# A 16-head softmax: the first eight heads exponentiated and summed one by one on ScalarE

### What is the reference?

```
q = l2norm((xn @ Wq) by head) * q_scale        # 16 heads of 64
k = l2norm([null_k, xn @ Wk]) * k_scale        # one key head for all
sim  = q @ k^T * 8 + position bias, then causal mask and key mask
attn = softmax(sim, axis=-1)
out  = layernorm((attn @ v) by head, joined, @ Wout) * g_out
z = out; twice: z = z + sum over the top 2 of 8 experts of w_e * swiglu_e(rmsnorm(z))
```

### What does the change do?

The low half's exponential becomes eight activations on ScalarE, one a head, each with the negated greatest of its head as bias and its sum accumulated by the same instruction (written to `c_sum`, announced by `c_total`). VectorE's subtraction and sum of the low half are gone, and its reduction of the low half writes the negated greatest. The high half is computed as before. Further, ScalarE's two weight roundings that stood between the two exponentials now stand behind both; VectorE's transpose of the low half now stands behind the high half's normalisation; and the semaphores that TensorE's dummy products wait for are others. The diff without the line that names the new semaphore:

```diff
@@ -473,20 +473,20 @@
             pe.matmul(ps[:, 1, 0:D], oT_b[:], att_at("wproj"), start=True, stop=False)
             pe.matmul(ps[:, 1, 0:D], pair_at("position"), pair_at("b_proj_row"), start=False, stop=True).then_inc(s["xb_mm"], 1)
 
-            pe.wait_ge(s["c_sub"], 1)
+            pe.wait_ge(s["c_max"], 1)
             warm(2, 6)
             pe.wait_ge(s["c_scaled"], 2)
             warm(2, 6)
             pe.wait_ge(s["c_biased"], 2)
             warm(2, 6)
-            pe.wait_ge(s["c_sum"], 1)
-            warm(2, 6)
             pe.wait_ge(s["c_max"], 2)
             warm(2, 6)
-            pe.wait_ge(s["c_sub"], 2)
+            pe.wait_ge(s["c_sub"], 1)
+            warm(2, 6)
+            pe.wait_ge(s["c_total"], HP)
             warm(2, 6)
             values(0)
-            pe.wait_ge(s["c_sum"], 2)
+            pe.wait_ge(s["c_sum"], 1)
             warm(1, 2)
             pe.wait_ge(s["c_inv"], 2)
             warm(1, 2)
@@ -700,9 +700,16 @@
                 link(act.activation(lq[:, v], mq[:, v], ACT.Ln, scale=LN_SCALE))
                 act.activation(rq[:, v], lq[:, v], ACT.Exp, scale=-0.5, bias=ln["half_log"][:]).then_inc(s["rq"], 1)
 
-            def exponential(i):
-                act.wait_ge(s["c_sub"], i + 1)
-                act.activation(exp_c(i), scores_c(i), ACT.Exp).then_inc(s["c_exp"], 1)
+            def exponential_low():
+
+                act.wait_ge(s["c_max"], 1)
+                for h in range(HP):
+                    act.activation(c_prob[:, h, :], scores_c(0)[:, h, :], ACT.Exp, bias=c_max[:, h:h + 1],
+                                   accum_out=c_sum[:, h:h + 1]).then_inc(s["c_total"], 1)
+
+            def exponential_high():
+                act.wait_ge(s["c_sub"], 1)
+                act.activation(exp_c(1), scores_c(1), ACT.Exp).then_inc(s["c_exp"], 1)
 
             act.wait_ge(s["half_log"], 1)
             query_gain(0)
@@ -711,10 +718,10 @@
             copy(qT[:, 4:8, :].rearrange("p c t -> p (c t)"), ps[:, 6, :]).then_inc(s["qT_high"], 1)
             split_hi(4)
             query_gain(1)
-            exponential(0)
+            exponential_low()
+            exponential_high()
             split_hi(5)
             split_hi(6)
-            exponential(1)
             split_hi(7)
             for n in range(3):
                 act.wait_ge(s["oc_mm"], n + 1)
@@ -1015,7 +1022,7 @@
             def greatest(i):
                 v = HEAD_HALVES[i]
                 dve.wait_ge(s["c_biased"], i + 1)
-                dve.tensor_reduce(c_max[:, v], scores_c(i), AX.X, ALU.max).then_inc(s["c_max"], 1)
+                dve.tensor_reduce(c_max[:, v], scores_c(i), AX.X, ALU.max, negate=(i == 0)).then_inc(s["c_max"], 1)
 
             def less_greatest(i):
                 v = HEAD_HALVES[i]
@@ -1024,12 +1031,12 @@
 
             def total(i):
                 v = HEAD_HALVES[i]
-                dve.wait_ge(s["c_exp"], i + 1)
+                dve.wait_ge(s["c_exp"], 1)
                 dve.tensor_reduce(c_sum[:, v], exp_c(i), AX.X, ALU.add).then_inc(s["c_sum"], 1)
 
             def one_over_total(i):
                 v = HEAD_HALVES[i]
-                dve.wait_ge(s["c_sum"], i + 1)
+                dve.wait_ge(s[("c_total", "c_sum")[i]], (HP, 1)[i])
                 dve.reciprocal(c_inv[:, v], c_sum[:, v]).then_inc(s["c_inv"], 1)
 
             def normalise():
@@ -1060,18 +1067,15 @@
             add_bias(0)
             query_squares(1)
             greatest(0)
-            less_greatest(0)
-
             scale(1)
             add_bias(1)
-            total(0)
-            one_over_total(0)
             greatest(1)
             less_greatest(1)
-            turn(0)
+            one_over_total(0)
             total(1)
             one_over_total(1)
             normalise()
+            turn(0)
             turn(1)
             dve.wait_ge(s["xb_mm"], 1)
             dve.wait_ge(d["x"], 16)
```

More of the change, by code:

```diff
@@ L220, in layer_kernel @@
             "xgT xc_read k_floor k_square inv_var rstd half_log kv_mm ssk rk kd kdT_mm kTb v_c qc_mm qT qT_high sq_q_low sq_q_high ssq_mm mq rq "
-            "sc_mm c_scaled c_biased c_max c_sub c_exp c_sum c_inv c_norm c_norm_high pT_c oc_mm oT out_mm "
+            "sc_mm c_scaled c_biased c_max c_sub c_exp c_sum c_total c_inv c_norm c_norm_high pT_c oc_mm oT out_mm "
             "gains nT_hi sq_zT nT zT ss_mm ms o_var nT_lo half_t half_t2 lr_mm gu_mm tanh_f a_f h_f hTf_mm hT_f hTf_last_mm hT_last "
```

### Where does the old version spend its time?

One profiled execution on the slowest core, in us unless ns is written; L12 is line 12 of the kernel. 1 busy time (PEld: TensorE's weight loads), 2 busy tenths in 40 slices (PEclk: granted clock), 3 DMA queues, 4 the chain that ended last, 5 costly groups with the idle time before them and its releaser, 6 DMA issues.

```text
span 63.6 us, 1663 instructions; the slowest of 8 cores (62.6 to 63.6 us)
## 1 busy us (share of the span) xinstructions
PE 57.3 (90%) x641; PEld 45.0 (71%) x641; DVE 38.5 (61%) x123; ACT 35.1 (55%) x95; POOL 18.6 (29%) x43
## 2 busy tenths in 40 slices
PE   4999999979986999779998989999998899999950
PEld 1354878956876779567435868888996888899940
DVE  0106567517895495589996127999930469998210
ACT  5302043424299977797676865789341477793200
POOL 4600005200778304759499316000000310000000
PEclk9999999999999999999999999999999999999999
DMA  0799999997899720000000000000000000000001
GB/s 0 126 164 232 297 365 316 299 289 284 273 343 309 320 93 0 0 5 15 0 0 0 10 0 0 0 0 0 0 0 0 0 0 0 10 0 0 0 0 41
DMA packets 2171, 6.02 MB, mean 95 GB/s; under 512 B 370, under 2 KB 1138, under 8 KB 1780
## 3 DMA queue, kind: packets, MB, share of 16 engines
q1 hardware_dynamic: 2164, 5.93, 31.1%
HBM read 5.86 MB, written 0.07 MB: 93 GB/s over the span
## 4 chain that ended last, share of the span: by engine, by line
PE 84%; ACT 6%; issue 2%; DVE 2%; POOL 1%
PE ps L281 13%; PE ps L544 11%; PE ps L509 7%; PE ps L512 6%; PE ps L515 6%; PE ps L528 4%; PE ps L458 3%; PE ps L420 3%; PE ps L367 2%; PE ps L334 2%; PE ps L449 1%; PE ps L326 1%; PE ps L307 1%; PE ps L537 1%; ACT oT L721 1%
## 5 line engine op out<-in xcount | busy, mean ns | idle before, releaser
L281 PE MATMUL ps<-const-bfloat16-1.0 128*128 128x512 bf16 x31 | 10.2, 465 | 0.8 <-PEq L1183 0.8
L735 ACT ACTIVATE tanh_f<-ps,st_half_t 128x256 f32<-128x256 f32 x16 | 7.2, 472 | 1.6 <-PE ps L515 1.3
L791 POOL TENSOR_TENSOR w_lo<-w_sb,w_hi 128x512 fp32r<-128x512 f32 x6 | 7.5, 1267 | 1.1 <-DVE w_hi L1058 1.1
L509 PE MATMUL ps<-w_hi,nT_hi 128*128 128x512 f32 x16 | 6.8, 424 | 0.7 <-ACT nT_hi L615 0.7
L1106 DVE SCALAR_TENSOR_TENSOR h_f<-ps,rt_w,a_f 128x256 f32<-128x256 f32 x16 | 7.0, 478 | 0.0
L281 PEld LDWEIGHTS ps<-const-bfloat16-1.0 128*128 128x128 bf16 x31 | 3.3, 119 | 4.9 <-issue 3.2
L512 PE MATMUL ps<-w_lo,nT_hi 128*128 128x512 f32 x16 | 6.5, 405 | 0.0
L615 ACT ACTIVATE hT_f<-ps 128x512 f32<-128x512 f32 (+1 forms) x8 | 4.4, 545 | 2.9 <-PE ps L528 1.9
L515 PE MATMUL ps<-w_hi,nT_lo 128*128 128x512 f32 x16 | 6.0, 394 | 0.0
L1101 DVE SCALAR_TENSOR_TENSOR a_f<-tanh_f,ps 128x256 f32<-128x256 f32 x16 | 6.0, 414 | 0.0
L845 POOL TENSOR_TENSOR st_half_t<-st_ms,power 128x1 f32<-128x1 f32 x2 | 1.1, 550 | 13.4 <-DVE st_ms L1089 11.0
(11 more groups left out here) (224 smaller groups left out, 119.4 us busy)
## 6 DMA issues: line engine op xcount, KB each, us to landing
w_sb<-in_w SPq DMA_DIRECT2D x3, 1024.0 KB, 14.2
woutT_sb<-in_w_outT SPq DMA_DIRECT2D x1, 512.0 KB, 7.7
wq_sb<-in_w_q SPq DMA_DIRECT2D x1, 512.0 KB, 11.5
gates_sb<-in_gates SPq DMA_DIRECT2D x1, 320.0 KB, 4.2
ups_sb<-in_ups SPq DMA_DIRECT2D x1, 320.0 KB, 5.1
downs_sb<-in_downs SPq DMA_DIRECT2D x1, 320.0 KB, 5.8
wqkv_sb<-in_w_qkv SPq DMA_DIRECT2D x1, 192.0 KB, 6.0
att_sb<-in_att SPq DMA_DIRECT2D x1, 192.0 KB, 6.4
```

The source lines that it names most:

```text
L281: pe.matmul(ps[:, bank, :], ones[:, 0:P], ones, start=True, stop=True)
L509: pe.matmul(ps[:, GU_BANKS[e], :], nT_hi[:], w13_hi[:, e, :], start=True, stop=False)
L735: act.activation(tanh_f[:, e, :], ps[:, GU_BANKS[e], 0:F], ACT.Tanh, scale=st[l]["half_t"][:]).then_inc(s["tanh_f"], 1)
L791: pool.tensor_tensor(w13_lo[:, e, :], w13_sb[:, e, :], w13_hi[:, e, :].bitcast(F32), ALU.subtract).then_inc(s["w13_lo_late"], 1)
```

### How fast was the old version?

| | |
|---|---|
| time, median of 2 runs | 66.44 us (65.79 to 67.1) |
| profiled execution, its time | 65.67 us |
| its span, slowest core | 63.6 us (all cores 62.6 to 63.6) |
| busy: TensorE, VectorE, ScalarE, GpSimd | 90%, 61%, 55%, 29% |
| TensorE's mean granted clock | 1.000 on every core |
| scores' first product on TensorE to the start of the first expert's product | 28.50 to 37.01 us |
| second half's values product starts | 34.09 us |

### What was expected?

The prediction took VectorE, TensorE and ScalarE to work in turns, the end following whichever transpose came later than before. A shift of 34.1 - 32.68 = 1.4 us, on an unstated base time, gave 67.7 us, range 66.7 to 68.9 us.

### Faster or slower?

The kernel now needs 1.3% more time.

The changed kernel took 66.79 us (median of 18 runs, 66.39 to 67.98), the kernel before 66.99 us (median of 17, 65.79 to 68.38), and the ratio of the compared runs is 1.0128, 95% interval 1.0091 to 1.0165: slower by 1.3%, or 0.0128 x 66 = 0.84 us. The ratio and the medians differ because the ratio leaves disturbed runs out: 11 of the 17 runs of before lay at 66.90 us or above, and in the four such runs of before made beside the experiments the slowest core's mean TensorE clock was 0.974. A second reading leaves the slowest core aside: over all cores with a mean clock of 0.997 or more, the span was 63.08 us in the kernel before (50 cores, seven runs made beside the experiments) and 63.92 us in the changed kernel (135 cores, 20 runs), 0.84 us longer. The profiled execution took 66.83 us with a span of 64.7 us on core 4.

What follows compares the result with a forecast made beforehand.

Steps and rivals of the forecast that it cites:

- slower by over 2%: For the whole kernel's time, the outcome given chance 0.55, against 0.42 for within 2% and 0.03 for faster by over 2%.
- the shift of 1.4 us: TensorE's first product with the values moves from 32.68 to about 34.1; copies, second product and output product move with it.
- The main cause: On VectorE, the first half's transpose follows the normalisation, at 33.50 or a little later, and delays TensorE's products by 1.4 us.
- The eight exponentials: On ScalarE, eight exponentials with accumulation replace one: 0.31 us a head, 2.5 us in all, from 29.4 to near 31.9.
- The step that failed: The second half's exponential, 31.92 before, comes no earlier; total, reciprocal and normalisation stand about where they stood.
- The other saving: VectorE loses a subtraction of 0.44 us, but its second half starts at most about 0.1 us sooner, gain ready at 29.49.
- the forecast of the order itself: First half's transpose at 33.50 or a little later, reciprocal ahead of total; TensorE's first product at about 34.1.
- with 0.22 us a head: Case on ScalarE: the second exponential waits for its subtraction alone, at about 31.4; shift 0.9 us, time 67.2 us.
- The condition that the clock stays up: The rest of the kernel is unchanged if TensorE's clock stays up through a new idle stretch of over 1 us.

### Why was the prediction right in its direction and too high in its size?

The prediction said 67.7 us (66.7 to 68.9) with slower by over 2% as the likeliest case. Measured were 66.79 us and a ratio of 1.0128: inside the range, slower, but by less than 2%. The range by itself tests little, since the median of the kernel before, 66.99 us, lies in it too. What can be tested is the shift of 1.4 us from which the 67.7 us were made, and 0.82 us were measured. (The time it was added to, 66.3 us, stands nowhere in the prediction, and 1.4 us of 66.3 us is 2.1%, barely over the 2%.)

**The main cause, as forecast.** The loss comes from the place of the low half's transpose in VectorE's queue. The prediction had it move behind the high half's normalisation and take TensorE's products with it, and so it did. In the changed kernel it stands behind the high half's sum, reciprocal and normalisation, and TensorE's product of the low half with the values, the ScalarE copies of it, the second product and the output product all follow it at the distances they had before. With that reordering alone, put into the kernel before, the ratio was 1.0199 and the product began 1.19 us later; with the whole change 1.0128 and 0.82 us. So by the trace the order costs more than the whole change does, and the rest of the change gives 0.37 us back; the ratios alone wouldn't show it, as their intervals overlap (1.0083 to 1.0315 and 1.0091 to 1.0165). In the changed kernel with the low transpose put ahead of the high half's normalisation, 0.38 of the 0.82 us came back.

**The low half's loss was not read off the transposes alone.** The low half's transpose started 1.15 us later (3.82 against 2.67 us behind the second gain's start), the product only 0.82 us. Before, the low transpose was done at 32.31 and the product began at 32.68, because twelve dummy products in TensorE's queue ran until then. The prediction counted from the product's old start, 32.68, and so had this right.

**The eight exponentials hardly delay anything, as forecast, but were put too high.** With one exponential in their place, the order kept and the low half's sums left out, the ratio was 1.0121 and the product began 0.06 us earlier. The prediction took 0.31 us a head and 2.5 us in all, from an accumulator read that followed an exponential of 8 columns by 0.20 us and 0.09 us more to the next instruction. Measured: 0.17 us to the read and 0.09 us after it, 2.11 us in all, 0.4 us less. By the Trainium skill, page "ScalarE: Activation LUTs", section "What ACT_TABLE_LOAD costs", an activation with a bias pointer takes about 280 ns plus 0.833 ns a column, and neighbours overlap by about 93 ns; for 33 columns that is an estimate of 307 ns, less 93 ns, or 0.21 us to the next start. In the trace the eight durations lie at 0.27 to 0.32 us, around the page's 307 ns, but the step to the next start, here the accumulator read, is shorter than the estimate: 0.17 to 0.18 us. The measurement decides.

**The step that failed.** The prediction said that the second half's exponential "doesn't come earlier, and total, reciprocal and normalisation stand about where they stood". It rested on the 0.31 us a head. They came about 0.4 us earlier: the high half's exponential 2.31 us behind the gain's start against 2.73 us, the normalisation 3.47 against 3.84 us. Two things had to hold for that, and both did. The eight heads let the next instruction start at 31.79, and the high half's subtraction ended at 31.74, because VectorE no longer makes the low half's sum and reciprocal between the bias and the greatest of the high half (the step from one to the other fell from 0.92 to 0.47 us). The other saving, the low half's subtraction, was lost as forecast: VectorE waited 0.34 us for ScalarE's gain. That is 0.4 us of the 0.6 us between the forecast shift of 1.4 us and the 0.82 us measured. The rest, 0.2 us, was too high in the forecast of the order itself: 34.1 is 4.91 us behind the gain's start, and with the order alone changed the product began 4.68 us behind it. There the forecast had the low transpose at the high one's distance from the normalisation, 0.47 us (33.03 to 33.50); the low one doesn't use the normalisation's result and starts 0.35 us behind its start. And it added some 0.1 us for the reciprocal.

The prediction had also worked out what was nearly measured: with 0.22 us a head, the second exponential would wait for its subtraction alone and the shift would be 0.9 us. A head took 0.26 us and not 0.22, but as the heads were done only 0.05 us behind the subtraction, the outcome was that case: a shift of 0.82 us.

**The stretch of idle TensorE.** The condition that the clock stays up held where the loss was read: 1.00 in the expert products of the profiled core. With three more dummy products in the stretch its length fell from 0.85 to 0.17 us, and the product still began 4.33 us behind the gain's start (ratio 1.011, 1.0031 to 1.0188), so it isn't the cause of the 0.82 us. Whether such a stretch makes falls of the clock more frequent stays open. Over all recorded runs of the changed kernel and those made beside the experiments, a core's mean clock was under 0.98 in 6 of 56 cases before, in 25 of 160 with the change, in 3 of 40 with the stretch filled, and in 9 of 32 with the order alone changed.

**What is left once the order is mended.** With the low transpose ahead of the normalisation the product was still 0.44 us late. By the trace the low half's sums now arrive at 31.9 and VectorE's reciprocal of them stands behind the high half's subtraction, so that GpSimd's normalisation of the low half starts 2.77 us behind the gain's start instead of 2.00 us and takes 0.63 us; in this program a transpose of the low half can't start before 3.40 us, against 2.67 us before. With one exponential in place of the eight that normalisation started 2.44 us behind: by this, 0.33 of the 0.77 us are the wait for the eight sums and 0.44 us the reciprocal's new place. So the eight exponentials, which cost at most 0.06 us in the order as changed, would count once the order is mended. That this floor holds the last 0.4 us was not tried by itself.

### What carries over to other kernels?

When one half of a computation is moved to another engine, follow that half to its first consumer: here work was saved on the busiest engine, and the consumer started later because the half's last step had been queued behind the other half. An instruction taken from an in-order queue pays only if what follows it isn't waiting for something else; of two savings of about 0.44 us one paid and one became a wait of 0.34 us. Dummy products that keep TensorE busy also set the earliest start of what is queued behind them, and hide that much of a delay: here 0.33 of 1.15 us.

### What did the hardware show beyond this?

TensorE's granted clock fell to its lower level (1.2 GHz) for somewhat over 3 us on single cores, and what that costs depends on where it falls. On core 6 of the changed kernel with the low transpose put ahead of the high half's normalisation (windows: stretch, length, busy time of each engine with instructions, granted clock, DMA):

```profile
28.00:29.00 1.00, 1.00 (x28) 0.68 (x16) 0.67 (x4) 0.94 (x6) 1.00 (x2) 0.74 0.08 25
29.00:30.00 1.00, 0.66 (x3) 0.50 (x5) 0.93 (x3) 1.00 (x9) 0.48 (x1) 0.50 0.00 0
30.00:31.00 1.00, 1.00 (x3) 0.41 (x3) 0.74 (x3) 1.00 (x8) 0.00 (x0) 0.50 0.00 0
31.00:32.00 1.00, 1.00 (x4) 0.29 (x2) 0.89 (x4) 1.00 (x3) 0.82 (x2) 0.55 0.00 0
```

There the dummy products took 3.51 us and ended at 33.48, although the transpose they stood in front of was done at 32.30 (31.85 + 0.45): products that compute nothing held the real one back by 1.2 us. TensorE had idled in parts of the 2 us before the fall (1.39 of 2 us busy from 26 to 28), but that doesn't tell this core apart: on core 0 of the changed kernel it was busy for 1.21 of 2 us in the same stretch, and the clock stayed at 1.00. In the changed kernel's profiled run core 5 had the same fall, 0.64 from 28 to 30 and 0.51 from 30 to 32. Its dummy products took 3.89 us, and the low half's product began 5.04 us behind the gain's start, where the other cores had 4.31. Its span, 64.3 us, still lies inside that of the others (63.5 to 64.7), because its gain had started 1.01 us earlier than that of core 4, the slowest.

On core 4 of the kernel before with only the order of the transposes changed the clock was 1.00 up to 36, with TensorE busy for 1.34 us from 32 to 34 and 1.31 us from 34 to 36, then 0.65 and 0.50 in the next two stretches of 2 us. The output product then took 3.52 us where core 3 took 2.00:

```profile
35.92 0.48 PE ps L449 x16
36.40 3.52 PE ps L458 x16
```

The Trainium skill, page "TensorE: Matmul & The Clock Gate", section "What's actually happening", says of a kernel's start that the number of matmuls run at the lower clock is "run-variable". No run here was read at its start; what these cores show is such variation in mid-kernel: they ran one program, and the clock fell on some of them only.
